# Order of work at four places of an eight-core spectral, wavelet and scan kernel

## The diff under test

Four places are reordered. At the start the upper rows of unit 0 are issued ahead of the first table and the second table goes behind unit 1 instead of unit 0; the level-1 lines of unit 1 are made in two halves, as those of unit 0 were. At the end of the forward phase the first half of the last pyramid and its subtraction come ahead of the last image's sums. In the first mix the stores of the gate parts wait until all eight groups of the mix are done. In the corner phase ScalarE copies the turned rows of unit 6 ahead of that unit's squares.

```diff
-        ones_set, first_in = pg.sem("a_ones_set"), pg.sem("a_first_in")
+        SPLIT = 2
+        ones_set, first_in = pg.sem("a_ones_set"), [pg.sem(f"a_first_in{u}") for u in range(SPLIT)]
...
-            return HB * 16 * (u // RING + 1) - 16 * (u % RING == 0) if u >= 0 else 0
+            return HB * 16 * (u // RING + 1) - 16 * (u % RING < SPLIT) if u >= 0 else 0
...
-                sp.dma_start(pg.tab[:, 0:first], consts[:, 0:first]).then_inc(pg.tab_in, 16)
                 for u in range(NU):
...
-                                     ).then_inc(first_in if (u, hb) == (0, 0) else loaded[u % RING], 16)
-                    if u == 0:
+                                     ).then_inc(first_in[u] if u < SPLIT and hb == 0 else loaded[u % RING], 16)
+                        if (u, hb) == (0, 0):
+                            sp.dma_start(pg.tab[:, 0:first], consts[:, 0:first]).then_inc(pg.tab_in, 16)
+                    if u == 1:
                         sp.dma_start(pg.tab[:, first:second], consts[:, first:second]).then_inc(pg.down_in, 16)
...
                 fw.pe_unit_modes(pe, NU - 1)
+                pyramid(NU - 1, range(1))
                 pe.wait_ge(fw.modes_out, B - 1)
                 fw.pe_sums(pe, B - 1)
-                pyramid(NU - 1, range(1))
                 pe.wait_ge(fw.tot_out, B)
...
-                    if u == 0:
-                        dve.wait_ge(first_in, 16)
+                    if u < SPLIT:
+                        dve.wait_ge(first_in[u], 16)
                         half_size(u, a[:, 0:CU], xr[:, 0:CU])
-                        dve.wait_ge(loaded[0], landed(0))
+                        dve.wait_ge(loaded[u % RING], landed(u))
                         op = half_size(u, a[:, CU:], xr[:, CU:])
...
+                less_corner(NU - 1, range(1))
                 fw.dve_sums(dve, B - 1)
-                less_corner(NU - 1, range(1))
                 fw.dve_modes(dve, B - 1)
...
                 if not lines:
+
+                    sp.wait_ge(mix_done, MQ)
                     gates.store(sp)
...
                     fw.act_rows(act, u)
-                    if u < NU - 1:
+                    if u < NU - 2:
                         square(u)
                     fw.act_turn(act, u)
+                    if u == NU - 2:
+                        square(u)
```

More of the change, by code:

```diff
@@ L511, in _ @@
                     s, k = divmod(u, KU)
-                    if u == 0:
-                        pe.wait_ge(first_in, 16)
+                    if u < SPLIT:
+                        pe.wait_ge(first_in[u], 16)
                     pe.wait_ge(loaded[u % RING], landed(u))
@@ L541, in _ @@
                 for u in range(NU):
-                    if u == 0:
-                        act.wait_ge(first_in, 16)
+                    if u < SPLIT:
+                        act.wait_ge(first_in[u], 16)
                     act.wait_ge(loaded[u % RING], landed(u))
@@ L608, in _ @@
                 for u in range(NU):
-                    if u > 0:
+                    if u >= SPLIT:
                         dve.wait_ge(loaded[u % RING], landed(u))
```

## The computation

```python
# layers 0 and 2: spectral convolution on the lowest 32 x 32 modes
x_ft = jnp.fft.rfftn(x, axes=(-2, -1))
Wt = jnp.einsum('or,rabi->oabi', proj.astype(jnp.complex64), coeff)
sub = jnp.einsum('bcij,ocij->boij', x_ft[..., :m1, :m2], Wt[:, :, :m1, :m2])
out_ft = out_ft.at[..., :m1, :m2].set(sub.astype(jnp.complex64))
...
# layer 1: three levels of a 3x3 low pass, halved into the upper left corner
approx = jax.lax.conv_general_dilated(temp, K, window_strides=(1, 1), padding='SAME', ...)
down = approx[:, :, ::2, ::2][:, :, :sh // 2, :sw // 2]
result = result.at[:, :, :sh // 2, :sw // 2].set(down.reshape(B, C, sh // 2, sw // 2))
...
# layer 3: gated scans in four directions, then a 1x1 mix of their channels
new = jnp.maximum(wr * prev + xr, 0.0)
out = jnp.maximum(jnp.einsum('bkhw,ck->bchw', ctx, conv_w) + conv_b[None, :, None, None], 0.0)
...
x = x + _L0_conv_ref(_gn(x), L0_conv_coeff_real, L0_conv_coeff_imag, L0_conv_proj)
x = x + _L1_conv_ref(_gn(x))
x = x + _L2_conv_ref(_gn(x), L2_conv_coeff_real, L2_conv_coeff_imag, L2_conv_proj)
x = x + _L3_conv_ref(_gn(x), L3_conv_weights, L3_conv_conv_w, L3_conv_conv_b)
```

## The kernel as it stood

| what | value |
|---|---|
| median of 3 runs | 665.1 us (661.0 to 675.02) |
| the profiled execution's own time | 662.11 us |
| its span, slowest core (core 5) | 660.2 us |
| spans of the cores | 651.6 to 660.2 us |
| mean granted TensorE clock of core 5 | 0.941 |
| PE busy | 556.0 us (84%) |
| DVE busy | 559.9 us (85%) |
| ACT busy | 416.9 us (63%) |
| POOL busy | 288.9 us (44%) |

### Its profile

The page is one execution under the profiler, slowest core; times in us unless marked ns, Lnnn a source line. Parts: engine busy times, 40 slices in busy tenths (PEclk is TensorE's granted clock), DMA queues, the critical chain, the costliest instruction groups (busy, mean ns, idle before and its releaser), DMA issues.

```text
span 660.2 us, 18838 instructions; the slowest of 8 cores (651.6 to 660.2 us)
## 1 busy us (share of the span) xinstructions
PE 556.0 (84%) x7466; PEld 302.3 (46%) x7466; DVE 559.9 (85%) x1086; ACT 416.9 (63%) x795; POOL 288.9 (44%) x409
## 2 busy tenths in 40 slices
PE   1699975768984677999999999797899889998994
PEld 0377665554442656555444544353334333333342
DVE  3699986565876546999999999898899999999992
ACT  0677745343754436565555655454599999998996
POOL 0001011000002000445444554343699999999997
PEclk9899987878997688899999999999799999999999
DMA  8999942119942472466666666753366566665663
GB/s 262 282 296 312 325 148 66 67 36 294 291 127 65 100 157 40 109 159 180 174 163 178 174 162 181 178 151 96 99 173 191 178 178 180 180 185 179 176 185 122
DMA packets 97560, 112.19 MB, mean 170 GB/s; under 512 B 8896, under 2 KB 76224, under 8 KB 97344
## 3 DMA queue, kind: packets, MB, share of 16 engines
q1 hardware_dynamic: 97472, 110.99, 59.2%
HBM read 71.50 MB, written 38.54 MB: 167 GB/s over the span
## 4 chain that ended last, share of the span: by engine, by line
PE 26%; ACT 17%; SPq 8%; issue 6%; DMA 3%; POOL 0%; ACTq 0%; POOLq 0%
PE ps L1811 16%; ACT modes L1875 7%; ACT s_cu L1861 6%; PE ps L1797 4%; SPq L200 3%; PE ps L1803 3%; SPq L1613 3%; ACT tab L1875 2%; PE ps L1777 2%; DMA s_part<-modes 2%; SPq L1611 2%; PE ps L1785 1%; DMA images<-in_x 1%; ACT modes L1873 1%; ACT modes L1871 1%
## 5 line engine op out<-in xcount | busy, mean ns | idle before, releaser
L1745 POOL TENSOR_TENSOR s_u<-low,images 128x256 f32<-128x256 f32 x224 | 163.2, 729 | 102.6 <-DVE low L1687 96.2
L1699 DVE TENSOR_TENSOR_SCAN s_ncx<-ps,images 128x512 f32<-128x512 f32 x112 | 135.9, 1213 | 0.0
L1709 DVE TENSOR_TENSOR_SCAN s_dx<-ps,s_ncx 128x255 f32<-128x255 f32 x192 | 120.8, 669 | 0.1
L1687 DVE SCALAR_TENSOR_TENSOR low<-s_u,ps 128x256 f32<-128x256 f32 x253 | 99.9, 395 | 9.3 <-PE ps L1777 5.2
L1811 PE MATMUL ps<-s_cu,conv_w 64*64 64x256 f32 x1024 | 82.7, 393 | 18.5 <-ACT s_cu L1861 18.5
L1861 ACT ACTIVATE s_cu<-s_u 128x512 f32<-128x512 f32 x127 | 80.1, 631 | 27.0 <-POOL s_u L1745 25.2
L1811 PE MATMUL ps<-s_ncx,conv_w 64*64 64x256 f32 x1024 | 79.9, 383 | 7.0 <-ACT modes L1871 5.3
L1751 POOL TENSOR_TENSOR modes<-modes,images 128x256 f32<-128x256 f32 x84 | 61.2, 729 | 3.1 <-ACT modes L1887 1.5
L1811 PE MATMUL ps<-s_dx,conv_w 64*64 64x256 f32 x768 | 59.7, 381 | 0.0
L1811 PEld LDWEIGHTS ps<-s_cu,conv_w 64*64 64x64 f32 x1024 | 31.8, 133 | 58.4 <-ACT s_cu L1861 51.8
L1871 ACT COPY modes<-ps 128x512 f32<-128x512 f32 x48 | 28.1, 586 | 44.9 <-DMA s_part<-modes 22.8
(11 more groups left out here) (248 smaller groups left out, 1074.0 us busy)
## 6 DMA issues: line engine op xcount, KB each, us to landing
images<-in_x SPq DMA_DIRECT2D x16, 1024.0 KB, 13.4
images<-s_part SPq DMA_DIRECT2D x61, 256.0 KB, 3.9
out<-modes SPq DMA_DIRECT2D x48, 256.0 KB, 2.4
images<-in_L_real SPq DMA_DIRECT2D x16, 512.0 KB, 11.7
images<-in_L_imag SPq DMA_DIRECT2D x16, 512.0 KB, 16.0
images<-in_x SPq DMA_DIRECT2D x28, 256.0 KB, 4.3
s_part<-modes SPq DMA_DIRECT2D x46, 128.0 KB, 3.3
s_part<-modes SPq DMA_DIRECT2D x92, 64.0 KB, 3.1
```

Of the source, the lines that this page charges most:

```text
L1687: op = nc.vector.scalar_tensor_tensor(carry[at % 2][:, :], prev, 0.0, g, ALU.max, ALU.mult)
L1699: nc.vector.tensor_tensor_scan(line(m, ncx[i][:].rearrange("p r w -> p (r w)")), line(m, pg.ps[:, H_GATES[m % 2]]), line(m, xs[tile_of(m)] ...
L1709: op = nc.vector.tensor_tensor_scan(line(m, dx[i][:, r, 1:W]), line(m, pg.ps[:, H_GATES[m % 2], r * W:(r + 1) * W][:, body]), line(m, ncx[ ...
L1745: op = nc.gpsimd.tensor_tensor(u[i][:, r, :], carry[at % 2][:, :], x, ALU.subtract)
```

## Forecast, written ahead of the run

Gains in the first 211 us, whose phases barriers join, are kept; the other 450 us, with TensorE and VectorE busy, stay. 1.1 + 0.9 + 1.1 + 0.7 = 3.8 us; from 665.1 us (fastest 661.0), forecast 660.5 us, range 655.5 to 665.5.

## Measured

Change in run time: -0.87%.

The kernel with the change took 657.81 us (median of 20 runs, 654.76 to 665.97), the kernel before 664.74 us (median of 20 runs). The ratio is 0.9913, 95% interval 0.9891 to 0.9935. That is 5.8 us of 664.7 us (0.0087 x 664.7), with 4.3 to 7.2 us by the interval: faster, and well under 2%. The forecast was 3.8 us. The ratio leaves out the runs in which the cores of one die ran longer at a lower clock, so it is not quite that of the two medians, which lie 6.9 us apart.

The account below looks back on a forecast made before the run.

Parts of the forecast that it names:

- Start: Start of the kernel: unit 1 lands ahead of the 320 KB second table, its row products start earlier; gain 1.1 us.
- End of the forward phase: Last pyramid could start at 94.6 instead of 96.71 us; sums and VectorE's reordered steps take part back; 0.9 us remain.
- First mix: Last group of the mix: TensorE's 1.85 us stop, taken for contention with stores, falls to 0.7 us; gain 1.1 us.
- Corner: Corner phase: turned copy stands behind the squares; moved ahead, the last unit's row products start 0.7 us sooner.
- feared slower end: Late gate stores stop TensorE behind the mix, deferred sums lose 1 us: about 668 us; over 2% slower, chance 0.02.

## Review

### Why the prediction was right in direction and too small

The forecast was 660.5 us, 3.8 us less than before, within 655.5 to 665.5 us. The measured 657.81 us lie in the range, but the gain was 5.8 us. The main cause of the gain is the shortening of TensorE's waits at four places ahead of the scans. These stages give 4.4 to 5.0 us of it, added up below, and the scans took as long as before (399.9 and 400.1 us in the median core). A quarter to a third of the sum, which was not forecast, is TensorE's clock: behind waits that became shorter, the granted clock no longer fell from 1.0 to 0.5. Counts of cores below go over the profiles of all kernels run, 8 cores each: the kernel before, the one after, and six that change or fill one place; a core counts as old or new by the order that its kernel has at the place in question.

**Start, forecast 1.1 us: right, for the reason given.** The argument was that unit 1 lands sooner by the length of the second table's transfer, and that the level-3 lines then still wait for unit 0's pyramid. They started 1.2 us earlier in the median core (35.1 to 33.9 us). With the order of the loads changed alone it was 1.1 us, and TensorE's row products of unit 1 came 1.1 us sooner as well. Working unit 1 in halves gave nothing: VectorE's wait for the pyramid grew from 3.6 to 5.4 us in the median core.

**End of the forward phase, forecast 0.9 us: the order was sized right, the clock was left out.** The argument was that the first half of the last pyramid could start 2.1 us sooner, of which the sums and VectorE's steps would take back the rest. It started 0.75 us behind the last level-3 line instead of 2.7 us. With this order changed alone, the median core took 10.1 us from the last level-3 line to the mix instead of 10.9 us. In the whole change, the four cores of die 1 took 7.3 us, since their clock stayed at 1.0. The mean is 9.1 us over 16 cores with the new order and 10.4 us over 40 cores with the old one, a gain of 1.4 us. With matmuls that fill TensorE's idle time there, all eight cores kept the full clock. The part beyond 0.8 us is luck of the profiled execution: die 1 had run at 0.81 of the clock for some stretches earlier in the phase, and TensorE stood idle for 0.6 to 1.7 us there and not for 3.2 us. That the one brought about the other is argued and was not tried alone. Without these four cores the mean is 9.7 us, a gain of 0.8 us, and 11 of the 12 cores left lost their clock with the new order too.

**First mix, forecast 1.1 us: right in mechanism, sized from one core.** The argument was that the early stores of the gate parts stretch a stop of TensorE in the last group. The late stores do shorten the stop of TensorE in the last group, by 0.57 us (1.43 to 0.87 us in the means of 40 and 24 cores). The forecast took the slowest core's 1.85 us as typical, where the median of the kernel before was 1.57 us. The way is seen in the transfers: TensorE goes on 1.1 to 1.6 us after a 16 KB packet of instructions has landed, in all 64 cores, and behind or beside the stores that packet landed 0.58 us later in the mean. Besides, in 6 of the 40 cores with early stores the clock fell behind that stop, and from the first projection to the first turn behind it took 6.0 us instead of 3.8 us; that happened in none of the 24 with late stores. Together it is 0.87 us in the mean from the start of the mix to that turn (26.3 to 25.4 us). So the sum of this place was nearly met, by a different split.

**Corner, forecast 0.7 us: this term was the mis-sized one.** It held only the wait of the last unit's row products for the turned copy, 1.50 us that became 0.77 us. It left out what the wait did: in 16 of 32 cores with the old order, the clock fell right behind it and the stretch to the phase's end took 1.6 us longer. With the new order, in none of 24. The mean from the scaling of the last unit to the phase's end went from 13.2 us to 11.7 us, 1.5 us. With this copy moved alone, the phase took 63.0 us instead of 64.8 us. With the old order and three useless matmuls in the wait, the clock held in all eight cores, which shows that the idle time was the cause. Why half of the cores kept their clock with the same wait stays open. The sign had stood in the profile before: in its slowest core the row products behind the wait took 1.81 us, and 1.08 us in the unit before.

The gains add up to 1.2 + 1.4 + 0.9 + 1.5 = 5.0 us, or 4.4 us with 0.8 us at the end of forward, both within the measured 4.3 to 7.2 us. The clock's share is 0.87 - 0.57 in the mix and 1.5 - 0.73 in corner, 1.1 us, and with the 1.4 - 0.8 at the end of forward 1.7 us. The sum is an estimate from one profiled execution of each kernel.

The feared slower end did not come: the late stores did not hold up the projections and turns (17.7 us from the mix to corner with them alone, 17.7 to 18.3 us in the kernels with early stores), and the deferred sums cost less than the earlier pyramid gave.

**Left open.** In the profiled execution after, the corner phase is only 0.6 us shorter, and not 1.9 us as with its part alone. The cores of its die 1 ran at 0.81 of the clock from about 156 to 167 us, and their corner phase took 64.5 to 65.9 us, where that of die 0 took 62.7 to 64.0 us. The whole change with the filling matmuls, whose corner phase is the same, took 63.1 us without such a stretch. Whether the change makes these stretches more frequent was not tried.

### What to carry to other kernels

A wait of TensorE ahead of a dense stretch has two prices: its own length, and the stretch at half clock if the clock falls, which it did in half the cores here behind 1.5 us and in none behind 0.77 us. Compare the duration of the first matmuls behind it with the same matmuls elsewhere; if they take nearly twice as long, shortening the wait can give more than the wait. Size a term from all cores and not from the slowest one, and look for the next gate before counting an earlier start: working a unit in halves let VectorE finish its level-2 lines about 2.2 us sooner (28.3 against 30.6 us in the median cores), which it spent waiting for the pyramid.

### What the runs showed of the hardware

- Three levels of the granted clock. Beside 1.00 and 0.50, the four cores of die 1 had stretches at 0.81 in both the forward and the corner phase of the profiled execution after. The Trainium skill, "TensorE: Matmul & The Clock Gate", section "Seeing it yourself", states a peak-current limit that takes a whole die to 13/16 of the clock once three of its cores run dense matmuls. The level (13/16 is 0.81) agrees with the profiles, and so do these stretches of die 1. The fall of a whole die does not agree elsewhere: early in the scans of the same execution, cores 2 and 3 fell for 3 to 8 us at a time while cores 0 and 1 stayed at full clock. With the late stores alone cores 0 and 1 ran at 0.81 for some 145 to 160 us of the scans, and with the filled forward phase cores 0, 1, 4 and 5 for some 140 to 160 us, and the other cores of their dies not at all. The cores that fell did so in pairs (0 and 1, 2 and 3, 4 and 5, 6 and 7), and the first fall of the two came within 0.4 us, each by its own time. Nor did it last as long as the load: in die 1 it came for some 3 to 13 us and left again, although the work went on, as in core 6:

```profile
44.00:46.00 2.00, 2.00 (x10) 1.08 (x8) 1.93 (x3) 0.60 (x2) 0.00 (x0) 0.81 1.01 308
46.00:48.00 2.00, 2.00 (x9) 0.54 (x4) 2.00 (x5) 0.59 (x1) 0.00 (x0) 0.81 0.97 299
...
52.00:54.00 2.00, 2.00 (x24) 1.83 (x22) 1.93 (x3) 1.94 (x5) 0.00 (x0) 1.00 0.98 296
```

- A slower TensorE made the phase shorter. VectorE sets the pace of the forward phase, so a lower clock in its middle cost nothing: from the level-3 lines of unit 1 to those of the last unit, die 1 took 58.9 to 59.4 us and die 0 took 59.1 to 59.2 us. TensorE's last work came up to 2.6 us later in die 1, and there the clock stayed up at the end.
- A matmul over all 128 output rows with 512 columns took 0.90 us (12 records in 5.42 us, two for each). The row products work in pairs on 64 rows each, and 16 records took 3.70 us at full clock, half as much per record. The filling matmuls were sized by the latter, and so came out twice too long.
- Instructions come in packets of 16 KB over the same DMA engines as data, and a block stopped TensorE for 0.66 to 2.12 us in the last group of the mix. The stop was 1.43 us in the mean with the stores of the gate parts under way and 0.87 us without.
